# Score rows read from a PSUM bank in layers 1 and 2, and the values of the float32 blocks written in four parts

### Which function is being tuned?

```python
def attention(h, adj, W, b, a, slope):            # one layer, slope per layer, layer 0 has no W
    wh = h @ W + b
    e = (wh @ a[:D]) + (wh @ a[D:]).T             # row score s_i, column score t_j
    e = leaky_relu(e, slope)                      # layer 1: no leaky_relu
    e = where(adj > 0, e, -9e15)
    return softmax(e, axis=1) @ wh                # layer 3: elu of this

x = layernorm(x + attention_l(x, adj, ...))       # for l = 0, 1, 2, 3
```

### What was edited?

`arows_of` gives `score_rows` the two rows of layers 2 and 3 from PSUM bank 5, columns 0 to 255. ScalarE copies them there once in `between(1)` (for layer 2) and once in `between(2)` (for layer 3). The rows of layers 0 and 1 stay in SBUF. `y_full` of layers 2 and 3 is written for 8 chunks at a time: the first part in `between`, each further part after the second chunk of the quarter before it, and TensorE waits for a part at the start of each quarter of the first superblock.

```diff
+        def arows_of(l, h):
+            return ps[:, 5, D * h:D * (h + 1)] if l > 1 else arows[l][:, h, :]
...
                 for q in range(S if l == 1 else AHEAD):
                     high_values(l, q)
+                if l < LAYERS - 1:
+                    act.wait_ge(arows_kept, 3)
+                    nc.scalar.activation(ps[:, 5, 0:2 * D], arows[l + 1][:, :, :].rearrange("p h k -> p (h k)"),
+                                         ACT.Copy).then_inc(arows_laid, 1)
...
                 for c in range(NC):
-                    if l > 1 and first and c == 0:
-                        pe.wait_ge(y_full_made, l - 1)
+                    if l > 1 and first and c % CHUNKS == 0:
+                        pe.wait_ge(y_full_made, (l - 2) * PARTS + c // CHUNKS + 1)
...
+                if t == 0 and l > 1:
+                    dve.wait_ge(arows_laid, l - 1)
                 for h in which or ((0, 1) if l in HAS_S else (1,)):
                     last = nc.vector.scalar_tensor_tensor(
-                        (G, Z)[h][:, t, :], rows, 1.0, arows[l][:, h, :], ALU.mult, ALU.mult,
+                        (G, Z)[h][:, t, :], rows, 1.0, arows_of(l, h), ALU.mult, ALU.mult,
                         accum_out=scores[:, bass.ds(TILES * s + t, 1), h])
...
                 if l > 1:
-                    v = vcol[:, :].rearrange("p (c b) -> p c b", b=2)
-                    nc.vector.tensor_copy(y_full[:, :, DL], v[:, :, 0])
-                    nc.vector.tensor_tensor(y_full[:, :, 0:DL],
-                                            X[:, :, :].rearrange("p (c b) d -> p c b d", b=2)[:, :, 0, 0:DL],
-                                            v[:, :, 0:1].broadcast_to([P, NC, DL]), ALU.mult)\
-                        .then_inc(y_full_made, 1)
+                    full_values(0)
+
+            def full_values(m):
+                c = slice(CHUNKS * m, CHUNKS * (m + 1))
+                v = vcol[:, :].rearrange("p (c b) -> p c b", b=2)[:, c, 0:1]
+                nc.vector.tensor_copy(y_full[:, c, DL:D], v)
+                nc.vector.tensor_tensor(y_full[:, c, 0:DL],
+                                        X[:, :, :].rearrange("p (c b) d -> p c b d", b=2)[:, c, 0, 0:DL],
+                                        v.broadcast_to([P, CHUNKS, DL]), ALU.mult).then_inc(y_full_made, 1)
...
                         step(l, s, slot, m, c)
+                        if l > 1 and first and c == 1 and m + 1 < PARTS:
+                            full_values(m + 1)
```

More of the change, by code:

```diff
@@ L163, in gat4 @@
         arows_kept = sem("arows_kept")
+        arows_laid = sem("arows_laid")
         bias_scored = sem("bias_scored")
```

### What does the profiler show before the change?

One profiled execution on the slowest core, in us unless ns is written; L12 is line 12 of the kernel. 1 busy time (PEld: TensorE's weight loads), 2 busy tenths in 40 slices (PEclk: granted clock), 3 DMA queues, 4 the chain that ended last, 5 costly groups with the idle time before them and its releaser, 6 DMA issues.

```text
span 3271.3 us, 46891 instructions
## 1 busy us (share of the span) xinstructions
PE 3159.9 (97%) x11291; PEld 1981.3 (61%) x11291; DVE 3134.0 (96%) x6636; ACT 1645.7 (50%) x2723; POOL 1844.9 (56%) x1536
## 2 busy tenths in 40 slices
PE   7999999999998899999899999999989999999998
PEld 4555555555554788888466555555545666666665
DVE  8999999999998999999899999999989999999998
ACT  6777777777774300000644444444445444444443
POOL 2433433433333311101788888888869788887886
PEclk9999999999999999999899999999989999999999
DMA  8888888888885344444122222222222222222220
GB/s 317 339 345 328 345 343 342 336 341 342 337 342 212 120 151 151 145 153 151 68 84 81 84 81 84 89 88 84 80 71 81 81 96 84 93 84 81 96 84 33
DMA packets 87438, 559.74 MB, mean 171 GB/s; under 512 B 10384, under 2 KB 11536, under 8 KB 21776
## 3 DMA queue, kind: packets, MB, share of 16 engines
q1 hardware_dynamic: 75840, 541.10, 43.7%
q10 hardware_dynamic: 11472, 17.44, 1.4%
HBM read 474.62 MB, written 71.30 MB: 167 GB/s over the span
## 4 chain that ended last, share of the span: by engine, by line
PE 56%; DVE 19%; issue 14%; POOL 7%; ACT 3%; DVEq 0%; DMA 0%; POOLq 0%; ACTq 0%
PE ps L959 14%; PE ps L965 13%; PE ps L902 12%; DVE split L1175 9%; DVE full L1175 4%; PE ps L974 3%; PE ps L945 3%; PE ps L975 3%; POOL split_lo L410 3%; POOL low L428 3%; PE ps L787 2%; PE ps L896 2%; PE ps L934 1%; PE ps L872 1%; ACT bytes_in L519 1%
## 5 line engine op out<-in xcount | busy, mean ns | idle before, releaser
L410 POOL TENSOR_TENSOR split_lo<-split,split_hi 128x512 fp32r<-128x512 f32 x1024 | 1297.1, 1294 | 280.1 <-ACT split_hi L732 275.7
L1175 DVE SCALAR_TENSOR_TENSOR full<-ps,ccol,mask 128x512 f32<-128x512 f32 x1792 | 1296.3, 740 | 22.4 <-PE ps L965 1.4
L965 PE MATMUL ps<-full,y_full 128*128 128x512 f32 x2048 | 1051.0, 595 | 4.5 <-DVE full L1175 3.0
L732 ACT ACTIVATE split_hi<-split 128x512 fp32r<-128x512 f32 x1024 | 621.3, 628 | 741.3 <-DVE split L1175 701.2
L1175 DVE SCALAR_TENSOR_TENSOR split<-ps,ccol,mask 128x512 f32<-128x512 f32 x1280 | 944.5, 738 | 3.6 <-POOL split_lo L410 3.6
L945 PE MATMUL ps<-split_lo,y_split_r 128*128 128x512 f32 x1024 | 790.3, 772 | 2.0 <-POOL split_lo L410 0.4
L902 PE MATMUL ps<-full,y 128*128 128x512 f32 x1536 | 763.8, 594 | 4.1 <-DVE full L1175 4.1
L428 POOL TENSOR_TENSOR low<-split,high 128x512 fp32r<-128x512 f32 x256 | 336.6, 1315 | 578.0 <-ACT high L682 578.0
L959 PE MATMUL ps<-bits_r,y_r 128*128 128x512 f32 x2048 | 472.1, 391 | 9.6 <-POOL y_r L418 5.8
L965 PEld LDWEIGHTS ps<-full,y_full 128*128 128x128 f32 x2048 | 381.2, 189 | 100.1 <-issue 5.0
L959 PEld LDWEIGHTS ps<-bits_r,y_r 128*128 128x128 f32 x2048 | 383.8, 188 | 91.8 <-POOL y_r L418 10.1
(11 more groups left out here) (124 smaller groups left out, 2438.9 us busy)
## 6 DMA issues: line engine op xcount, KB each, us to landing
adj_in<-in_adj_dram SPq DMA_DIRECT2D x256, 1024.0 KB, 6.9
mask<-mask_scratch SPq DMA_DIRECT2D x192, 1024.0 KB, 4.8
mask_scratch<-mask SPq DMA_DIRECT2D x64, 1024.0 KB, 4.2
X<-Xnew ACTq DMA_DIRECT2D x48, 256.0 KB, 4.1
X<-in_x_dram SPq DMA_DIRECT2D x4, 1024.0 KB, 11.5
out_dram<-Xnew ACTq DMA_DIRECT2D x16, 256.0 KB, 2.0
arows<-in_L_gnn_a_dram ACTq DMA_DIRECT2D x1, 128.0 KB, 6.0
W<-in_L_gnn_W_fc_dram ACTq DMA_DIRECT2D x1, 64.0 KB, 9.8
```

The source lines that it names most:

```text
L410: nc.gpsimd.tensor_tensor(split_lo[:, c % RING, :], split[:, c % RING, :], split_hi[:, c % RING, :].bitcast(F32), ALU.subtract).then_inc(l ...
L732: nc.scalar.activation(split_hi[:, c % RING, :], split[:, c % RING, :], ACT.Copy)\
L965: pe.matmul(to, y_full[:, c, :], full[:, c % RING, :], start=opens, stop=False, skip_group_check=True).then_inc(full_free, 1)
L1175: done = nc.vector.scalar_tensor_tensor(weights, rows.rearrange("p (t i) -> p t i", t=TILES), ccol[:, bass.ds(PB * m + c * 2 + b, 1)], bit ...
```

### What were the times without the change?

| | before |
|---|---|
| median of three runs | 3273.47 us |
| time of the profiled execution | 3273.2 us |
| its span in the profile | 3271.3 us |
| mean granted TensorE clock | 0.987 |
| TensorE busy | 3159.9 us, 97% |
| VectorE busy | 3134.0 us, 96% |
| ScalarE busy | 1645.7 us, 50% |
| GpSimd busy | 1844.9 us, 56% |

### What did the forecast say?

VectorE was taken to pace layer 2, closely followed by TensorE, which caps the gain. From 3273.5 us, 21 came off for layer 2's superblocks and 1 for the y_full parts: 3251.5, predicted as 3252 us, range 3243 to 3263.

### Faster or slower?

Run time stayed within half a per cent, down by 0.45%.

The kernel with the change takes 3259.24 us (median of five runs, 3258.83 to 3259.36) against 3273.47 us before: ratio 0.9955, 95% interval 0.9941 to 0.997. It is 14.2 us faster, inside the range of the prediction and 7 us above the 3252 us that it named.

A forecast was written before the change was run, and what follows sets the result against it.

The forecast's parts named there:

- the sum: Whole kernel: 3273.5 us less 21 for layer 2's scoring superblocks and 1 for the parts of y_full, 3251.5 us.
- the term of the parts: Starts of two layers: writing y_full in parts gains 0.6 us in each, some 1 us in all.
- get in each other's way in SBUF: Layer 2 scoring products: VectorE and GpSimd collide at 789 ns with both operands in SBUF, against 342 ns with one in PSUM.
- capped by TensorE at 51.2 us a superblock: Layer 2: a superblock falls from 52.65 us only to about 51.2, TensorE's length read from layer 3.
- relieved of 3.2 us: Layer 2: eight scoring products at about 0.4 us each bring VectorE from 52.65 to 49.5 us a superblock.
- the term of 21 us: Layer 2: 15 superblocks that hold scoring, each 1.4 us shorter, give 21 us.
- Layer 1 was to absorb slightly longer products in VectorE's slack: Layer 1: GpSimd nearly idle, TensorE the limit; products on PSUM slightly longer, taken up by VectorE's slack.
- the parts that move behind go into VectorE's slack in the first superblock: First superblock of layers 2 and 3: the later parts of y_full fit into VectorE's slack; no cost was counted.
- its sentence on the other side: Strongest opposing case: PSUM products still collide with GpSimd and pay longer access, making 3285 us; slower by over 0.2%: chance 0.03.
- more stalls from the y parts: Within the opposing case: writing y_full in parts adds stalls, given no size of its own, towards 3285 us.
- 0.06 x 248: Within the opposing case: longer PSUM access costs 0.06 us more for each of 248 products.

### Why the sum came out 7 us short

The cause of the outcome: the score rows in PSUM alone took 21.0 us off (3273.69 to 3252.68 us), and writing `y_full` in four parts put 6.3 to 6.6 us back (the parts alone: 3273.69 to 3280.01 us; the whole change against the rows alone: 3259.24 against 3252.68 us). The prediction had the first as 21 us and the second as a gain of 1 us. That the total still fell into the range of 3243 to 3263 us is owed to the width of the range, not to the term of the parts, which had the wrong sign.

The product was said to be slow because VectorE and GpSimd get in each other's way in SBUF, which a PSUM operand avoids. That held. In the kernel before, the timeline shows a product ending only when a GpSimd instruction does:

```profile
2028.83 3.81 POOL L410 TENSOR_TENSOR split_lo<-split,split_hi 128x512 fp32r<-128x512 f32 x3
...
2031.44 1.35 DVE L1022 SCALAR_TENSOR_TENSOR Z<-Xnew,arows 128x128 f32<-128x128 f32 x1
2032.61 1.32 POOL L398 TENSOR_TENSOR xsums<-xsums,Xnew 128x512 f32<-128x512 f32 x1
...
2033.90 2.57 POOL L410 TENSOR_TENSOR split_lo<-split,split_hi 128x512 fp32r<-128x512 f32 x2
2034.05 1.28 DVE L1022 SCALAR_TENSOR_TENSOR G<-Xnew,arows 128x128 f32<-128x128 f32 x1
```

The product of 2031.44 ran until 2032.79, just behind the last of GpSimd's subtractions, which ended at 2032.64; in layer 1, where GpSimd is nearly idle, the same product took 0.28 us (median of 120). With all rows in PSUM but one of the two in layer 2 put back into SBUF, the products of that row took 812 ns and those beside them 276.

The Trainium skill, page "SBUF — State Buffer", section "Who interferes with whom", states that a VectorE instruction with two SBUF inputs contends with a GpSimd instruction that reads SBUF, that the order of issue decides which of the two is blocked, and that a VectorE instruction with at most one SBUF input, outside the modes that use both ports, does not contend with GpSimd. By that rule the products with a PSUM row run free; the traces agree, with 276 ns against 812.

The gain was said to be capped by TensorE at 51.2 us a superblock (512 rows, 16 to a layer), where VectorE, relieved of 3.2 us, would have come to 49.5. That held too: 51.11 us, the same as in layer 3, and 52.66 before. For VectorE alone the 49.5 us came out by two errors that met. A product with a PSUM row takes 273 to 278 ns, not the 342 ns of the tail's product that it was compared with, against 711 and 789 ns before, so the eight products gave back some 3.8 us and not 3.2; but another instruction, the negated mean, moved onto a running GpSimd subtraction and took 1.24 us instead of 0.16. In all VectorE's busy time in a superblock fell by 2.6 us, from 52.1 to 49.5. Its size changed nothing, as the cap was elsewhere: with half of the products of layer 2 back in SBUF the time rose by only 0.7 us.

That the term of 21 us was met to the microsecond is in part luck. It was added up as 15 superblocks at 1.4 us. Between the first and the last tail of layer 2 the kernel gained 18.9 us, as each full superblock gave 1.55 us and the first 2.8, but the last gave 3.95 back. Another 1.1 us came at each of the two layer boundaries, where the last block's products no longer wait for GpSimd (one had taken 1.34 us), 21.1 us in all. The prediction had nothing for those 2.2 us and nothing for what the last one gives back.

Layer 1 was to absorb slightly longer products in VectorE's slack. They were no longer (277 ns before, 275 after, medians), and its superblocks took 29.92 us in both kernels; the 0.35 us by which its last tail came later had arisen before its first.

The parts of `y_full`: the front became 0.6 us shorter in each layer, exactly as said, since the first tile then waits for the spread row of w. The step that failed is "the parts that move behind go into VectorE's slack in the first superblock". VectorE had the slack; GpSimd had none. In that superblock GpSimd needs 3.18 us for two chunks (four blocks of 128 columns), TensorE 3.11 and VectorE less, so GpSimd sets the pace. A part of `y_full` has both its inputs in SBUF, so each part that met a running GpSimd stretched a pair of subtractions from 2.54 to 3.5 us (in layer 3 the last of them met the rounding of the values instead, 1.73 us where it takes 0.74). Three of those, and 0.9 us of other delay, made 3.9 us in each of two layers. With the parts moved four chunks later, one of them met an idle GpSimd in the execution that was traced, and 1.9 us were left, which is two stretches. The prediction had named this collision, "more stalls from the y parts", in its sentence on the other side, but on VectorE's account and not on GpSimd's; it is the same mechanism as the gain, with the sign turned. The 3285 us of that sentence do not follow from its term: 0.06 x 248 = 14.9 us over 3273.5 are 3288 us, more stalls not counted. And the 0.06 us did not exist, since the product with its second input in PSUM was no longer than the one with both in SBUF.

### What carries over to other kernels?

An instruction on VectorE with two operands in SBUF, beside a busy GpSimd, can cost a multiple of its length (here 0.71 to 0.81 us on average, and up to 1.36, for one of 0.28). If one operand is small and constant, one copy of it into a free PSUM bank frees every use; here the copy took ScalarE 0.37 us a layer. Before work is moved out of a serial stretch and into a busy one, ask which engine paces that stretch, and whether the moved instruction holds that engine up, not only whether its own engine has room. When two engines pace a stretch within 3% of each other, the gain from speeding up one ends at the other's own length. Here that length could be read beforehand from a stretch where the second was busy without a gap (layer 3: 51.2 us read, 51.11 measured).

### What did the runs show of the hardware?

- A 128x128 float32 product with a sum along the row takes 276 to 278 ns with its second input in PSUM, no longer than the 280 ns that is the median of such products with both inputs in SBUF over the whole kernel before, most of which met no GpSimd instruction. The 343 ns of the product in the tail belong to another form (first input in PSUM, a column of numbers from SBUF).
- In the two sizes seen here, what GpSimd loses in a collision goes with the length of VectorE's instruction. A product of 0.28 us that came between two GpSimd instructions left them nearly as they were (1.32 us for the one of 2032.61, where 1.29 is its length after the change), while a part of 1.20 us stretched a pair of them by 0.97. VectorE can lose far more than its own length: the 0.28 us became 1.35.
- A very small instruction can wait as long as a large one. In the superblocks of layer 2 after the change, the negated mean of 4 columns, with one input, took 1244 ns on average, where it took 162 ns before: its place had moved onto a running GpSimd subtraction. It cost nothing here, as TensorE paces the stretch. The Trainium skill, page "SBUF — State Buffer", section "Who interferes with whom", lists `tensor_scalar` among the forms that can use both ports and so contend with GpSimd; the trace agrees, with 0.16 us in the first row below, before the change and with GpSimd just idle, and 1.33 us in the last, inside a run of twelve subtractions without a gap.

```profile
2065.99 0.16 DVE L1233 TENSOR_SCALAR minus<-mv 128x4 f32<-128x4 f32 x1
...
2042.57 15.15 POOL L415 TENSOR_TENSOR split_lo<-split,split_hi 128x512 fp32r<-128x512 f32 x12 [6.90 <-ACT split_hi L741]
...
2055.17 1.33 DVE L1247 TENSOR_SCALAR minus<-mv 128x4 f32<-128x4 f32 x1
```
